# Attention in a five-layer kernel: the weighted sum of a step placed last in TensorE's order, behind all of the step's row-major score pieces

### What is the reference?

```python
# causal, in each of the two expert blocks; B=4, S=1024, 16 heads of 8
scores = jnp.einsum('bqhd,bkhd->bhqk', q, k) * scale
scores = jnp.where(causal[None, None], scores, jnp.finfo(scores.dtype).min)
probs = jax.nn.softmax(scores, axis=-1)
attn = jnp.einsum('bhqk,bkhd->bqhd', probs, v).reshape(B, S, NH * HD)
...
# full attention, computed in blocks of keys
s_blk = jnp.einsum('bhqd,bhkd->bhqk', q, k_blk) * scale
m = jnp.max(s_blk, axis=-1, keepdims=True)
e = jnp.exp(s_blk - m)
num = num + jnp.einsum('bhqk,bhkd->bhqd', e, v_blk)
den = den + jnp.sum(e, axis=-1, keepdims=True)
...
return num / den
```

### What was edited?

Within a step the order on TensorE was: transposed pair 0, pieces of part 0, transposed pair 1, pieces of part 1, weighted sum of the previous step, pieces of part 2. Now the pieces of part 2 come ahead of the weighted sum. The matmuls, their number, the banks and all waits are as they were; the other engines' programs are unchanged.

```diff
                             st_pe(pe, u, k, p)
                             for n in range(*done_by[u, k, p]):
                                 score_pe(pe, n)
+                        for n in range(*done_by[u, k, 2]):
+                            score_pe(pe, n)
                         if k or u:
                             weigh(pe, *((u, k - 1) if k else (u - 1, NK - 1)))
-                        for n in range(*done_by[u, k, 2]):
-                            score_pe(pe, n)
                         if u and k == LATE_O:
                             turn_o(pe, u - 1, 1)
```

### What does the profiler show before the change?

One profiled execution on the slowest core, in us unless ns is written; L12 is line 12 of the kernel. 1 busy time (PEld: TensorE's weight loads), 2 busy tenths in 40 slices (PEclk: granted clock), 3 DMA queues, 4 the chain that ended last, 5 costly groups with the idle time before them and its releaser, 6 DMA issues.

```text
span 3388.3 us, 46331 instructions
## 1 busy us (share of the span) xinstructions
PE 2946.0 (87%) x16608; PEld 1318.2 (39%) x16728; DVE 2409.9 (71%) x4819; ACT 1732.3 (51%) x2350; POOL 388.7 (11%) x503
## 2 busy tenths in 40 slices
PE   3799999799993788559999979999649999999995
PEld 1344444366651222223444436666422333333324
DVE  6888888255556999687888834555648888888854
ACT  1266666433224888225666662332123777777772
POOL 2011111100000233211111110000100000000001
PEclk8699999899996999668999989999767999999997
DMA  4210110000000000150011000000160111111001
GB/s 108 91 28 19 28 28 10 1 1 0 0 2 9 1 0 1 32 139 19 19 28 28 19 1 1 0 0 1 32 160 3 33 33 34 24 29 31 19 6 30
DMA packets 63082, 88.48 MB, mean 26 GB/s; under 512 B 10680, under 2 KB 37944, under 8 KB 62136
## 3 DMA queue, kind: packets, MB, share of 16 engines
q1 hardware_dynamic: 62888, 85.92, 10.2%
HBM read 59.94 MB, written 22.54 MB: 24 GB/s over the span
## 4 chain that ended last, share of the span: by engine, by line
PE 45%; DVE 6%; issue 4%; ACT 2%; SPq 1%; POOL 1%; DMA 1%; DVEq 0%; POOLq 0%; ACTq 0%
PE psum L530 11%; PE psum L653 11%; PE psum L633 10%; PE psum L826 6%; PE psum L815 3%; DVE m_max L552 2%; ACT e_t L745 2%; SPq L490 1%; DMA k_dram<-k_parts 1%; PE psum L661 1%; DVE q_stack L1348 1%; PE psum L269 1%; PE psum L997 1%; DVE h_tok L237 0%; PE psum L527 0%
## 5 line engine op out<-in xcount | busy, mean ns | idle before, releaser
L552 DVE TENSOR_REDUCE m_max<-psum 128x4 f32<-128x512 f32 (+4 forms) x2304 | 1390.8, 656 | 253.4 <-PE psum L530 241.4
L745 ACT ACTIVATE e_t<-psum 128x1024 f32<-128x1024 f32 (+3 forms) x1280 | 1076.8, 893 | 539.9 <-PE psum L633 536.8
L530 PE MATMUL psum<-k_stack,q_stack 96*128 96x512 bf16 (+3 forms) x3328 | 821.8, 323 | 38.1 <-ACT v_all L457 10.9
L633 PE MATMUL psum<-q_stack,k_stack 120*128 120x512 bf16 (+4 forms) x2560 | 660.6, 349 | 5.8 <-ACT e_t L745 4.2
L653 PE MATMUL psum<-e_t,v_all 128*9 128x512 f32 (+3 forms) x5120 | 589.3, 532 | 12.4 <-POOL e_t L768 10.9
L530 PEld LDWEIGHTS psum<-k_stack,q_stack 96*128 96x128 bf16 x3328 | 270.1, 99 | 640.5 <-DVE m_max L552 417.1
L826 PE MATMUL psum<-h_t,k_stack 128*128 128x512 f32 x1024 | 465.3, 598 | 7.9 <-DVE e_t L914 7.9
L955 ACT ACTIVATE e_t<-psum 128x512 f32<-128x512 f32 x256 | 152.0, 597 | 496.7 <-PE psum L826 496.6
L914 DVE TENSOR_TENSOR e_t<-e_t,psum 128x512 f32<-128x512 f32 x256 | 175.4, 688 | 288.2 <-ACT e_t L955 286.6
L633 PEld LDWEIGHTS psum<-q_stack,k_stack 97*128 97x128 bf16 (+1 forms) x2560 | 231.5, 98 | 226.9 <-ACT e_t L745 49.2
L815 PEld LDWEIGHTS psum<-k_stack,e_t 128*128 128x128 f32 x2048 | 247.5, 192 | 57.4 <-issue 57.4
(11 more groups left out here) (176 smaller groups left out, 2116.2 us busy)
## 6 DMA issues: line engine op xcount, KB each, us to landing
q_stack<-q_dram SPq DMA_DIRECT2D x144, 192.0 KB
q_dram<-q_parts SPq DMA_DIRECT2D x120, 128.0 KB, 2.4
k_stack<-k_dram SPq DMA_DIRECT2D x48, 192.0 KB
k_stack<-k_dram SPq DMA_DIRECT2D x96, 48.0 KB
k_stack<-in_w SPq DMA_DIRECT2D x2, 2048.0 KB, 8.3
k_dram<-k_parts SPq DMA_DIRECT2D x24, 128.0 KB
q_stack<-m_t SPq DMA_DIRECT2D x64, 48.0 KB
q_stack<-in_zero_rows SPq DMA_DIRECT2D x3, 768.0 KB
```

Source lines behind the costliest of these rows:

```text
L530: ins = pe.matmul(psum[:, bank, o0:o0 + w], q_stack[0:SROWS, head, qt * P:(qt + 1) * P], k_stack[0:SROWS, k_head, k0:k0 + w], start=not di ...
L552: dve.tensor_reduce(dst, src, AX.X, ALU.max).then_inc(score_free, 1)
L633: ins = pe.matmul(psum[:, 3 + 2 * p + j, off:CH], k_stack[0:rows, k_head, kt * P:(kt + 1) * P], q_stack[0:rows, head, q0:(h + 1) * CH], st ...
L745: act.activation(e_t[:, k % 2, 2 * p:2 * p + 2, off:CH], psum[:, 3 + 2 * p:5 + 2 * p, off:CH], ACT.Exp).then_inc(e_ready, 1)
```

### How long did it take before?

| what | value |
|---|---|
| time, median of 3 runs | 3392.36 us (3392.29 to 3392.41) |
| the profiled execution: its own time | 3389.99 us |
| its span | 3388.3 us |
| TensorE matmul busy | 2946.0 us, 87% |
| VectorE busy | 2409.9 us, 71% |
| ScalarE busy | 1732.3 us, 51% |
| GpSimd busy | 388.7 us, 11% |
| mean granted TensorE clock | 0.922 |

### What did the forecast say?

The prediction took TensorE as the limit in the full attention. Stalls there of 45 to 50 us and a net loss of about 10 us in the causal attentions made some 56 us: 3448 us, range 3405 to 3480.

### Faster or slower?

Slower: a run takes 1.0% more time than it did.

The changed kernel takes 3425.2 us (3424.26 to 3426.35) where the kernel before takes 3392.3 us: a ratio of 1.010, 95% interval 1.0088 to 1.0112. It is 33 us slower.

What follows compares the result with a forecast made beforehand.

Steps and rivals of the forecast that it cites:

- TensorE is the limit of the full attention: Full attention: matmuls fill all 550 us of the stretch, VectorE busy 484, ScalarE 390; order alone can gain nothing, only lose.
- The mechanism, three banks and a fourth piece too early: Full attention: a step's fourth piece needs the first's bank before its release, so TensorE stalls about 0.2 us a step.
- The spacing of 1.09 us: Full attention, new order: without a wait, a step's fourth piece would start 1.09 us behind its first.
- What the bank needs, 1.26 to 1.31 us: Full attention: 0.43 us to the reduction, 0.62 to 0.67 for it, about 0.06 to the load, 0.15 to the matmul.
- 45 to 50: Full attention: the loss in us from stalls of about 0.2 us in about 234 of the 256 steps.
- The causal attentions, 18 us lost against at most 10.9 us won back, net about 10 us: Two causal attentions: 0.05 us a step over 360 steps lost, at most 10.9 us of mask waiting regained; net about 10 slower.
- The strongest way to the other side, a release in time and 3382 us: Release reaches TensorE in time, full attention unchanged, causal ones recover 10.9 us: 3382 us; faster by over 0.2% given 0.07.

### Why was the prediction right in its direction and too large in its size?

**The main cause of the 33 us.** Row-major score pieces share three PSUM banks, and a bank comes free 1.17 us after its piece's matmul has started (0.42 us until VectorE begins, 0.69 us for the reduction, 0.05 us until TensorE's next weight load). The new order puts the fourth piece of a step of the full attention 1.09 us behind the first; it waits 0.08 us, the step grows from 2.82 to 2.91 us, and the full attention loses 22 us. The two causal attentions lose 9 us between them, by the same shortage of banks (below). With all four pieces in a row (0.65 us apart, first to fourth) the step was 3.34 us and the kernel took 3527.5 us. With reductions halved in the full attention (half of the columns left out of the row maxima) the new order's step was 2.82 us again. With one piece kept behind the weighted sum it was 2.82 us too, though the weighted sum still stood later than in the old order. So it is the crowding of pieces, and not the late weighted sum, that costs.

**TensorE is the limit of the full attention, so order can only lose there: right, but the row given for it shows less than was said.** The stretch had 550 us of matmul time in 550 us both before and after, with 3.4% fewer matmuls after. What bears it out is that halving the reductions in the old order left the steps at 2.82 us, and that eight matmuls of 0.22, a weighted sum of 0.98 and 0.09 us for the turn into it add up to that.

**The mechanism, three banks and a fourth piece too early: right.** The spacing of 1.09 us was read rightly as well: with the halved reductions, where nothing waits, it measured 1.09.

**What the bank needs, 1.26 to 1.31 us: too long, and this is the step that failed.** The sum was 0.43 us to the reduction, 0.62 to 0.67 for it, 0.06 to the weight load and 0.15 from there to the matmul. The 0.15 us were read in the kernel before, where a load stood at 2904.34 and its matmul at 2904.49. There a transposed pair was still streaming:

```profile
2904.06 0.60 PE L633 MATMUL psum<-q_stack,k_stack 120*128 120x512 bf16 x2
```

Two matmuls take 0.44 us, which ends at 2904.50, so the 0.15 us were TensorE's own work and no cost of the release. Where TensorE really waits, the matmul starts within 0.01 us of the load. Reduction and load together were put a little too short, at 0.68 to 0.73 us where they take 0.74. The need is 1.17 us and the stall 0.08 us, where 0.2 us were forecast; 234 steps of 0.09 us are 21 us, not 45 to 50. (Measured are 22: the 42 steps that also turn outputs or maxima lose about 0.13 us each.) So a load that was released early says nothing of when the engine is free. The Trainium skill, "TensorE: Matmul & The Clock Gate", section "Architectural detail: the array is 16× 32×32, not 1× 128×128", says that the queue can pull a weight load ahead of matmuls in flight. The trace agrees, by the load at 2904.34, which starts while the pair is under way.

**The causal attentions, 18 us lost against at most 10.9 us won back, net about 10 us: the net came out at 9 us, but by other terms.** By its own terms the net was 7 us or more. The loss was larger: three short pieces are issued in half a microsecond, faster than VectorE reduces them, and a diagonal piece behind them waits 0.52 us, 28 times, 14.6 us in each of the two attentions. The gain was larger as well, since one term was left out: the turned output had waited for its bank, 6.8 us in each attention by start times, and no longer does, as it now stands behind the weighted sum. The mask wait gave 4.8 us in both together. These terms make 29.2 less 18.4, 10.8 us, 1.6 us more than the traces show. Two errors cancelled here, so the agreement is no support for the estimate.

**The strongest way to the other side, a release in time and 3382 us: it failed narrowly.** The release was late by 0.08 us. With the last piece of each step left behind the weighted sum, in all three attentions, the full attention kept its 2.82 us step and the kernel took 3370.1 us, 21 us less than before, mostly by the turned output's waits and with the mask wait unchanged.

About 3 us of the difference lie outside the three attentions' steps, and their cause stays open.

### What carries over to other kernels?

Where n buffers rotate between a fast producer and a slower consumer, look at every n + 1 products in the new order, across the boundary of a step too: the time from the first to the last of them has to be at least the time for which a buffer is held, here 1.17 us where the consumer was idle. Put one long operation that needs no such buffer inside each such group, not at its end. Read that time where the producer really waits: between a load and a matmul in a busy stretch lies the engine's own work. And where busy time says 100%, count instructions or measure a step.

### What did the runs show of the hardware that was not expected?

- A stall of 0.08 us in each step left TensorE's busy time at 550 of 550 us, and a stall of 0.52 us is shown as 0.35: matmuls of 512 columns are drawn 0.38 us long and start 0.22 us apart.
- From a bf16 piece into the f32 weighted sum TensorE takes 0.31 us where a next bf16 matmul comes after 0.22; the weighted sum's first weight load starts with its matmul (2931.02), while bf16 loads run ahead of theirs. It is paid in either order.
- A reduction of 512 columns is shown as 0.69 us long, but with pieces at hand the next one starts after 0.60 to 0.61 us, the first after idle time included (with 256 columns 0.42 and 0.33 us). For VectorE's rate the distance of starts counts, for the release of a bank the shown end: the load that waited for it came 0.05 us behind it.
